# First projection of an adaLN transformer block: high halves first, halves made from PSUM, modulation pieces summed by TensorE

**Profile.** One profiled execution on the slowest core, in us unless ns is written; L12 is line 12 of the kernel. 1 busy time (PEld: TensorE's weight loads), 2 busy tenths in 40 slices (PEclk: granted clock), 3 DMA queues, 4 the chain that ended last, 5 costly groups with the idle time before them and its releaser, 6 DMA issues.

```text
span 278.8 us, 5233 instructions; the slowest of 8 cores (271.0 to 278.8 us)
## 1 busy us (share of the span) xinstructions
PE 241.0 (86%) x1724; PEld 213.1 (76%) x1724; DVE 186.4 (67%) x299; ACT 139.8 (50%) x234; POOL 69.0 (25%) x47
## 2 busy tenths in 40 slices
PE   0173999499989898399999999999999999999994
PEld 0172787278666676289999899898998989999982
DVE  1558699398786934864867778587966766673255
ACT  2534773337758678662745536553555534641200
POOL 5076354727258565940000000000000000000000
PEclk9999999779999999655899999999999999999998
DMA  5999476979979952460384373884365558000002
GB/s 120 347 299 318 178 224 168 327 191 226 227 215 242 257 219 108 160 217 3 142 282 172 115 252 109 309 280 157 113 266 182 196 175 248 35 0 2 0 0 75
DMA packets 16298, 49.88 MB, mean 179 GB/s; under 512 B 1808, under 2 KB 3088, under 8 KB 16272
## 3 DMA queue, kind: packets, MB, share of 16 engines
q1 hardware_dynamic: 16272, 49.55, 56.4%
HBM read 45.88 MB, written 3.67 MB: 178 GB/s over the span
## 4 chain that ended last, share of the span: by engine, by line
PE 70%; ACT 7%; DVE 7%; DMA 6%; issue 5%; POOL 2%; SPq 1%; DVEq 0%; ACTq 0%; POOLq 0%
PE ps L1035 19%; PE ps L1036 19%; PE ps L1037 19%; DMA stk<-qk_scratch 2%; DMA xv<-in_x 2%; ACT stk L488 2%; PE ps L1105 2%; ACT w_hi L453 2%; PE ps L1045 2%; DMA qk_scratch<-qkh 1%; PE ps L1107 1%; PE ps L1203 1%; POOL probs L360 1%; PE ps L1137 1%; PE ps L1166 1%
## 5 line engine op out<-in xcount | busy, mean ns | idle before, releaser
L1035 PE MATMUL ps<-hx,w_hi 128*128 128x256 f32 (+1 forms) x288 | 84.6, 294 | 4.6 <-DVE hx L695 4.6
L1036 PE MATMUL ps<-hx,w_hi 128*128 128x256 f32 (+1 forms) x288 | 84.0, 292 | 0.0
L1037 PE MATMUL ps<-hx,w_lo 128*128 128x256 f32 (+1 forms) x288 | 83.8, 291 | 0.0
L453 ACT ACTIVATE w_hi<-raw 128x1024 fp32r<-128x1024 f32 (+1 forms) x62 | 60.8, 1033 | 14.1 <-PE ps L1037 6.4
L658 DVE TENSOR_TENSOR w_lo<-raw,w_hi 128x1024 fp32r<-128x1024 f32 x50 | 59.0, 1227 | 13.1 <-ACT w_hi L453 12.4
L1035 PEld LDWEIGHTS ps<-hx,w_hi 128*128 128x128 f32 x288 | 55.6, 193 | 7.1 <-issue 6.1
L1036 PEld LDWEIGHTS ps<-hx,w_hi 128*128 128x128 f32 x288 | 55.6, 193 | 1.0
L1037 PEld LDWEIGHTS ps<-hx,w_lo 128*128 128x128 f32 x288 | 55.5, 193 | 0.9
L548 ACT ACTIVATE stk<-probs 128x512 fp32r<-128x512 f32 x16 | 10.2, 634 | 50.6 <-DVE probs L800 50.6
L1037 PE MATMUL ps<-w_hi,stk 128*128 128x512 f32 x72 | 28.5, 396 | 0.0
L355 POOL TENSOR_TENSOR w_lo<-raw,w_hi 128x1024 fp32r<-128x1024 f32 (+1 forms) x12 | 25.9, 2183 | 7.9 <-ACT w_hi L453 7.9
(11 more groups left out here) (187 smaller groups left out, 425.7 us busy)
## 6 DMA issues: line engine op xcount, KB each, us to landing
raw<-in_pieces SPq DMA_DIRECT2D x72, 512.0 KB, 5.0
qk_scratch<-qkh SPq DMA_DIRECT2D x8, 384.0 KB, 5.7
stk<-qk_scratch SPq DMA_DIRECT2D x6, 256.0 KB, 5.7
stk<-qk_scratch SPq DMA_DIRECT2D x3, 384.0 KB, 4.1
xv<-in_x SPq DMA_DIRECT2D x4, 256.0 KB, 5.8
trig<-in_trig SPq DMA_DIRECT2D x1, 768.0 KB, 9.5
stk<-qk_scratch SPq DMA_DIRECT2D x6, 128.0 KB, 5.5
hx<-qk_scratch SPq DMA_DIRECT2D x2, 256.0 KB, 7.4
```

What stands on the lines that cost most here:

```text
L453: nc.scalar.activation(w_hi[:, k % NSLOT, 0:width(k)], raw[:, PLACE[WEIGHTS[k]] % NRAW, 0:width(k)], ACT.Copy).then_inc(hi_done, 1)
L1035: mm(out_ap, l_hi, r_hi, start=start and n == 0, stop=False)
L1036: mm(out_ap, l_hi, r_lo, start=False, stop=False)
L1037: last = mm(out_ap, l_lo, r_hi, start=False, stop=stop and n == len(parts) - 1)
```

**Old kernel.**

| | before |
|---|---|
| median of 2 runs | 280.5 us (280.08 to 280.92) |
| profiled execution, its time | 280.4 us |
| span of its slowest core (of 8) | 278.8 us (271.0 to 278.8) |
| TensorE busy | 241.0 us (86%) |
| VectorE / ScalarE / Gpsimd busy | 186.4 / 139.8 / 69.0 us |
| share of TensorE in the chain that ended last | 70% |

**Reference program.**

```python
mod = (_silu(L0_c) @ L0_wmod).reshape(L0_c.shape[0], 6, 1, -1)
sa, ca, ga, sb, cb, gb = (mod[:, n] for n in range(6))
h = _layernorm(x) * (1 + ca) + sa           # x: 4 x 512 x 512, float32
qkv = h @ W_qkv.T + b_qkv                   # then rope on q and k
x = x + ga * attention(q, k, v)             # 16 heads of 32, causal, and an output projection
h = _layernorm(x) * (1 + cb) + sb
x = x + gb * experts(h)                     # 8 experts weighed by a router
```

**Patch.** The first four modulation pieces are no longer folded: TensorE takes both partial sums and adds them in PSUM. ScalarE makes `h_hi` from PSUM, beside VectorE, which makes `ht`; they take turns so that they do not read one chunk's bank at the same time. The low half of the first weight piece moves from Gpsimd to VectorE, and that of the second goes behind Gpsimd's two low halves of h, which are now those of chunks 1 and 3. `qk_tile(0)` does all products with `h_hi` before those with `h_lo`.

```diff
@@ -110,7 +110,7 @@
     return range(max(EARLY, upto(STAGE[first] - 1)), upto(STAGE[last or first]))
 
 
-ON_DVE = [2 <= k < 6 or k >= EARLY for k in range(NW)]
+ON_DVE = [k != 1 and k < 6 or k >= EARLY for k in range(NW)]
 
 SEQ = MODS[0:4] + WEIGHTS[0:6] + MODS[4:12] + WEIGHTS[6:]
 PLACE = {p: i for i, p in enumerate(SEQ)}
@@ -271,6 +271,7 @@
         lora_part = lambda key, part: lora[:, key[1], int(key[0] == "down"), part, :]
 
 
+        HT_ORDER = (1, 0, 3, 2)
         R_LOGITS, R_Z, R_DIST = 2, 3, 7
         quadrant = lambda n: slice(n * DK, (n + 1) * DK)
 
@@ -361,6 +362,7 @@
                       .then_inc(mod_folded, 1)
 
                 def h_low(c):
+                    pool.wait_ge(ht_done, HT_ORDER.index(c) + 1)
                     pool.wait_ge(h_hi_done, c + 1)
                     nc.gpsimd.tensor_tensor(h_lo[:, c, :], ht_of(c), h_hi[:, c, :].bitcast(f32), ALU.subtract).then_inc(h_lo_pool, 1)
 
@@ -394,12 +396,9 @@
                 nc.gpsimd.tensor_tensor(of_head[KHL:KMX, :], ident[KHL:KMX, KHL:KHL + NM], ident[KHL:KMX, KHL + NM:KMX], ALU.add)\
                   .then_inc(of_head_done, 1)
                 pool.wait_ge(of_head_done, 1)
-                for m in range(4):
-                    fold(m)
-                low(0)
+                h_low(1)
+                h_low(3)
                 low(1)
-                h_low(2)
-                h_low(3)
 
                 times_cos(0)
                 qk_low(0)
@@ -454,8 +453,10 @@
                                          ACT.Copy).then_inc(hi_done, 1)
 
                 def h_high(c):
-                    act.wait_ge(ht_done, c + 1)
-                    nc.scalar.activation(h_hi[:, c, :], ht_of(c), ACT.Copy).then_inc(h_hi_done, 1)
+                    if c % 2:
+                        act.wait_ge(ht_done, c)
+                    nc.scalar.activation(h_hi[:, c, :], ps[:, BS + c, :], ACT.Identity, scale=modT[:, NC + c:NC + c + 1],
+                                         bias=modT[:, c:c + 1]).then_inc(h_hi_done, 1)
 
                 def add_bias(g):
 
@@ -558,6 +559,9 @@
                 nc.scalar.activation(wr_hi[:, :], wr, ACT.Copy).then_inc(wr_hi_done, 1)
                 high(0)
                 high(1)
+                act.wait_ge(modT_done, 1)
+                act.wait_ge(mod_read, 1)
+                act.wait_ge(lnt_ready, NC)
                 for c in range(NC):
                     h_high(c)
                 for k in range(2, 5):
@@ -688,9 +692,12 @@
 
                 def first_norm_out(c):
                     dve.wait_ge(lnt_ready, c + 1)
+                    if c % 2 == 0:
+                        dve.wait_ge(h_hi_done, c + 1)
                     modulate(0, c, ht_of(c), ps[:, BS + c, :]).then_inc(ht_done, 1)
 
                 def h_low(c):
+                    dve.wait_ge(ht_done, HT_ORDER.index(c) + 1)
                     dve.wait_ge(h_hi_done, c + 1)
                     V.tensor_tensor(h_lo[:, c, :], ht_of(c), h_hi[:, c, :].bitcast(f32), ALU.subtract).then_inc(h_lo_dve, 1)
 
@@ -847,15 +854,16 @@
                     sum_mod(m)
                 dve.wait_ge(wr_hi_done, 1)
                 V.tensor_tensor(wr_lo[:, :], wr, wr_hi[:, :].bitcast(f32), ALU.subtract).then_inc(wr_lo_done, 1)
+                low(0)
                 modulation(0)
                 dve.wait_ge(modT_done, 1)
                 dve.wait_ge(mod_read, 1)
+                first_norm_out(1)
                 first_norm_out(0)
-                first_norm_out(1)
+                first_norm_out(3)
+                first_norm_out(2)
                 h_low(0)
-                first_norm_out(2)
-                h_low(1)
-                first_norm_out(3)
+                h_low(2)
                 for k in range(2, 5):
                     low(k)
                 rotate(0)
@@ -1039,15 +1047,21 @@
 
                 def mod_columns(m):
 
-                    pe.wait_ge(mod_folded, m + 1)
+                    if m >= 4:
+                        pe.wait_ge(mod_folded, m - 3)
+                    else:
+                        pe.wait_ge(mod_summed, 2 * (m + 1))
+                    parts = 1 if m >= 4 else 2
                     for k in range(2):
                         col = 2 * m + k
-                        last = mm(ps[:, BM, col:col + 1], mod_sum[:, m % 4, 0, k * P:(k + 1) * P], ones[:, 0:1], start=True, stop=True)
+                        for h in range(parts):
+                            last = mm(ps[:, BM, col:col + 1], mod_sum[:, m % 4, h, k * P:(k + 1) * P], ones[:, 0:1],
+                                      start=h == 0, stop=h == parts - 1)
                     last.then_inc(mod_done, 1)
 
                 def mod_row(m):
 
-                    pe.wait_ge(mod_folded, m + 1)
+                    pe.wait_ge(mod_folded, m - 3)
                     q, half = divmod(m - 8, 2)
                     pe.wait_ge(v_done, 3 + q)
                     mm(ps[:, BT + q, half * MH:(half + 1) * MH], ones[:, :], mod_sum[:, m % 4, 0, :], start=True, stop=True)\
@@ -1068,13 +1082,26 @@
                         pe.wait_ge(qk_read, 2 * g)
                     wh, wl = chunked(hi(w), NC), chunked(lo(w), NC)
                     mine = lambda ap: ap.rearrange("p (b o n) -> p b o n", b=NT, o=SHARE)[:, :, 0, :]
+                    queries = ps[:, BQ, 0:Q].rearrange("p (b n) -> p b n", b=NT)
+                    if g == 0:
+                        for c in range(NC):
+                            pe.wait_ge(h_hi_done, c + 1)
+                            mm(ps[:, BK, :], wh[:, c, P:2 * P], h_hi[:, c, :], start=c == 0, stop=False)
+                            mm(ps[:, BK, :], wl[:, c, P:2 * P], h_hi[:, c, :], start=False, stop=False)
+                        for c in range(NC):
+                            mm(queries, wh[:, c, 0:P], mine(h_hi[:, c, :]), start=c == 0, stop=False)
+                            mm(queries, wl[:, c, 0:P], mine(h_hi[:, c, :]), start=False, stop=False)
+                        for n, c in enumerate((1, 3, 0, 2)):
+                            pe.wait_ge(h_lo_pool if c % 2 else h_lo_dve, c // 2 + 1)
+                            mm(ps[:, BK, :], wh[:, c, P:2 * P], h_lo[:, c, :], start=False, stop=n == NC - 1)
+                            last = mm(queries, wh[:, c, 0:P], mine(h_lo[:, c, :]), start=False, stop=n == NC - 1)
+                        last.then_inc(proj_ready, 1)
+                        return
                     for c in range(NC):
-                        if g == 0:
-                            pe.wait_ge(h_lo_dve if c < 2 else h_lo_pool, c % 2 + 1)
                         three(ps[:, BK, :], [(wh[:, c, P:2 * P], wl[:, c, P:2 * P], h_hi[:, c, :], h_lo[:, c, :])],
                               start=c == 0, stop=c == NC - 1)
                     for c in range(NC):
-                        last = three(ps[:, BQ, 0:Q].rearrange("p (b n) -> p b n", b=NT),
+                        last = three(queries,
                                      [(wh[:, c, 0:P], wl[:, c, 0:P], mine(h_hi[:, c, :]), mine(h_lo[:, c, :]))],
                                      start=c == 0, stop=c == NC - 1)
                     last.then_inc(proj_ready, 1)
```

**Effect.** Slower: a run takes 0.7% more time than it did.

The changed kernel takes 283.19 us (median of 27 runs, 279.28 to 288.06), the kernel before 280.86 (26 runs beside them). The ratio is 1.007, with a 95% interval of 1.0041 to 1.01: slower by some 2 us.

The account below looks back on a forecast made before the run. Until the first projection a chain of small steps on four engines bounds the kernel, beyond it TensorE. The projection starts 1.2 us earlier, but engines taking turns make the rope 0.4 later, reaching the end: 280.9 us, range 278.7 to 283.6.

Parts of the forecast that it names:

- VectorE and Gpsimd meeting: Before the first rope: both engines hold each other up on SBUF operands, so the projection's 1.2 us lead is not kept.
- The modulation columns: Ahead of the first projection: two products for each one, 7.08 us, start 1.47 earlier at 16.57, end near 23.65, 2.07 later.
- The projection starts 1.2 us earlier: First projection: starts near 24.9 instead of near 26.05, as the wait behind the modulation columns shrinks.
- The direct way from PSUM: Between columns and projection: ScalarE makes the first high half from PSUM for about 0.69, plus some 0.5 for copying and handing over.
- If the two engines take turns: Behind the first low halves: low products, first rope and a later modulation piece's load come about 0.4 us later than before.
- The load of a later modulation piece: Waits for the second weight split on Gpsimd, now behind two low halves of h; comes about 0.4 us later.
- Should the engines hardly meet: Faster side: VectorE and Gpsimd hardly meet, the projection ends about 1.5 us earlier and the time is 279.0.
- Behind the projection TensorE is the limit: After the low products, first rope and piece load: TensorE is the limit, so the shift of about 0.4 us reaches the end.
- If VectorE keeps Gpsimd out through its splits: Slower side: VectorE keeps Gpsimd out through all three weight splits, and the time is near 283.5.
- The doubled products: Modulation columns on TensorE: two products for each, 7.08 us; as the experiments' rival, they alone make the loss, no chance given.

**Why the prediction was right, and where it was not.**

The prediction was 280.9 us, 1.001 of the time before, with a range of 278.7 to 283.6, on the argument that an earlier projection would be eaten up by VectorE and Gpsimd meeting, that is, holding each other up while both read SBUF operands. The measured time is 283.19, 1.007 of the kernel before (1.0041 to 1.01). That it lies in the range, near its upper end, owes something to the range's width: the mechanism was named, but its size was far off, 0.4 us forecast and 2.9 measured at the first rope of the cores that make the time. The main cause of the loss is that meeting: the change puts Gpsimd's low half of the second weight piece behind its low halves of h, on top of VectorE's three weight splits, which then take 7.3 us instead of 3.7 on every core and stand in the chain ahead of the first rope. With that one instruction moved back into Gpsimd's idle time the splits took 3.48, the first rope ended some 3.4 us earlier, and the kernel took 1.0037 (0.9988 to 1.0087) of the time before. With a useless subtraction put in its place the splits took 6.84 and the kernel 1.0126 (1.0013 to 1.0239). In the profile the meeting made the rope late only where it came on top of slow products: on the three cores of eight whose first products ran at TensorE's lower clock the rope ended 27.25 us after the first transpose, on the other five at 24.1 to 24.3, no later than before. With the instruction moved back it ended at 23.85 on cores with slow products.

The Trainium skill, "SBUF — State Buffer", section "Who interferes with whom", says that a VectorE instruction with two SBUF inputs contends with a Gpsimd instruction that reads SBUF, that one with at most one SBUF input outside the 2-port modes does not, and that the shared port pair is an exclusive lock. The trace agrees: VectorE's subtraction takes 0.68 us by itself and 1.77 over Gpsimd's, while its read of PSUM beside a Gpsimd subtraction takes 0.81, and 0.80 without one in the kernel before.

Step by step:

- The modulation columns (TensorE's sums over the partitions) take 2 x 3.54 us and end 2.07 later: right on three cores of eight, where they took 6.8 us and ended 10.3 us after the first transpose, 2.0 later than the median before (8.3). On the other five they took 3.7 to 4.0, at TensorE's upper clock level, and ended at 7.1 to 7.4. The price was read from one core at the lower level.
- The projection starts 1.2 us earlier: by the medians of the two groups of cores it starts 0.7 earlier on the three and 3.6 on the five (11.67 and 8.73 us after the first transpose, 12.33 before). The direct way from PSUM was sized about right: from the end of the columns to the projection it took 1.4 us on seven cores and 1.6 on one, where the forecast had about 1.25 and the kernel before took 3.7 to 4.6. What the forecast lacked is that the columns end early where the clock is up.
- If the two engines take turns, the first rope comes 0.4 us later: this is the mis-sized term. They do take turns, but I left Gpsimd's product with the cosines (2.14 us) out of the turns; it gets in between two of VectorE's splits. One split took 3.41 us behind Gpsimd's split and another 2.87 behind that product, where one alone takes 1.21. The rope ended 2.9 us later on the three cores with slow columns (27.25 against a median of 24.34 before) and no later on the five. The slowest core makes the time.
- The load of a later modulation piece, which waits for that low half, comes late too: right, and it costs something by itself: with the instruction moved back and only this load held, the runs took 1.7 us more on average than with the load free, 1.0109 (1.0058 to 1.016) of the time before. In the change it is hidden: on core 2 ScalarE waited 2.13 us for the piece, and then still 2.63 for the rope.
- Should the engines hardly meet, the time is 279.0: this price fell. Without the meeting the rope ended earlier than before on most cores, and the time was still 1.0037. With the folds put back as well, the rope ended 1.9 us earlier than before (mean of the cores) and the time was 1.0016 (0.9967 to 1.0064).
- Behind the projection TensorE is the limit and a shift reaches the end: this held in part. In the profile of the run with the instruction moved back and the folds put back the first scores started 2.0 us earlier than before and the end came only 1.2 earlier. The lead shrank between the second norm and the experts, where TensorE ran at a granted clock of 0.50 for 16.6 us on average against 14.1 before, and the stretch took 28.3 us against 27.0. The runs' mean span shows no gain at all (274.5 against 274.0); where the rest went stays open.
- If VectorE keeps Gpsimd out through its splits, 283.5: it did not; it was VectorE that was held. The time came near that number by another way.

The doubled products were not the main cause. With the folds put back in the change, and so without doubled products, the kernel took 1.0112 (1.004 to 1.0184), and with the doubled products alone in the kernel before 1.0026 (0.998 to 1.0072). A share is not excluded: with 46 transposes put ahead, so that the first products took 3.7 to 5.1 us on every core, the change took 1.0052 (1.0 to 1.0104), with the meeting as it was.

**What to carry to other kernels.**

When work is moved between VectorE and Gpsimd, write down what reads two SBUF operands on either in the same stretch, the later link of the chain included, and look for the stretch in which one of them idles: here one instruction moved over two others was worth the whole loss. A time that is that of the slowest of eight cores has to be reckoned from several cores, not from one: the price of the first products differed by a factor of 1.8 between cores of one execution. An engine that works in order can hide a second late thing behind the first (here the late piece behind the late rope), so when one of the two is taken away, the other should be tried by itself.

**What the runs showed of the hardware.**

The same 32 small instructions behind the first transposes took 3.7 to 4.0 us on five cores and 6.8 on three, in one execution; in another execution of the same kernel it was four and four, and partly other cores. With 46 transposes put ahead, while TensorE otherwise waited for x, they took 3.7 to 5.1 on all eight, so more work just before was enough for the higher pace; why cores differ without it was not settled. The Trainium skill, "TensorE: Matmul & The Clock Gate", section "What's actually happening", says that "the default state is throttled, and activity releases the throttle"; this run agrees.

The granted clock in the profile's rows reads 1.00 for core 2 from 17 to 23 us, where these instructions ran at the lower pace, so at the start of a trace the pace of equal instructions has to be read, and not that row alone.

While TensorE waited 3.9 us for the second norm, the granted clock fell to 0.50 (1.2 GHz), for 6.8 us on one core and 20.5 on another of the same execution. Over 80 profiled cores the stretch from there to the experts' second SiLU took 25.2 to 29.6 us, the longer the more of it ran at 0.50 (6.8 to 20.5 us), so up to 4 us between cores with the same work are made there, more than the whole loss of this change.

VectorE's first split, 1.21 us alone, took 2.91 over Gpsimd's subtraction on 96 partitions (2.33 us), whose result nothing uses, and 3.41 over the real one on 128 (2.35 us alone): the wait does not ask what becomes of the result.
